# Output bias and second input summed by a transfer, instead of a bias matmul, for groups 6 to 15

**Profiler page.** The page is one execution under the profiler, slowest core; times in us unless marked ns, Lnnn a source line. Parts: engine busy times, 40 slices in busy tenths (PEclk is TensorE's granted clock), DMA queues, the critical chain, the costliest instruction groups (busy, mean ns, idle before and its releaser), DMA issues.

```text
span 264.4 us, 8126 instructions; the slowest of 8 cores (263.0 to 264.4 us)
## 1 busy us (share of the span) xinstructions
PE 210.8 (80%) x1962; PEld 145.0 (55%) x1962; DVE 218.7 (83%) x901; ACT 202.7 (77%) x543; POOL 171.0 (65%) x364
## 2 busy tenths in 40 slices
PE   0005764977999999899889999999999987777881
PEld 0002222436999999376766666766666644433440
DVE  2788999788767573876889999999999999989775
ACT  1299979865277888658979989999989988766672
POOL 8943111637999963602326787797787787787883
PEclk9999999599999999999999999999999999999999
DMA  6936611386656761594000110111100111110012
GB/s 131 289 122 174 167 27 25 33 224 177 173 167 187 201 202 52 149 306 183 1 4 1 43 41 4 41 46 40 43 29 15 41 41 43 40 43 12 31 42 79
DMA packets 16642, 24.27 MB, mean 92 GB/s; under 512 B 7318, under 2 KB 8020, under 8 KB 16595
## 3 DMA queue, kind: packets, MB, share of 16 engines
q1 hardware_dynamic: 16595, 23.74, 31.2%
HBM read 19.01 MB, written 4.72 MB: 90 GB/s over the span
## 4 chain that ended last, share of the span: by engine, by line
PE 37%; DVE 30%; issue 18%; ACT 6%; DMA 3%; POOL 2%; DVEq 1%; SPq 1%; ACTq 0%; POOLq 0%
PE PS L1464 7%; PE PS L1466 6%; PE PS L1465 6%; DVE work L1284 6%; DVE stats L1045 4%; DVE work L1154 4%; PE PS L1418 4%; DMA hs<-xb 3%; PE PS L1427 2%; PE PS L1386 2%; PE PS L1400 2%; DVE XN L1094 1%; PE PS L1353 1%; PE PS L1354 1%; DVE stats L1213 1%
## 5 line engine op out<-in xcount | busy, mean ns | idle before, releaser
L895 ACT ACTIVATE work<-PS,wsel 128x128 f32<-128x128 f32 x256 | 79.3, 384 | 13.9 <-PE PS L1466 13.7
L1284 DVE SCALAR_TENSOR_TENSOR work<-PS,wsel,work 128x128 f32<-128x128 f32 x192 | 65.2, 340 | 8.4 <-PE PS L1466 2.0
L1464 PE MATMUL PS<-weh,XN 128*128 128x384 f16 (+1 forms) x128 | 44.9, 351 | 10.1 <-DVE work L1284 5.0
L1466 PE MATMUL PS<-weh,XN 128*128 128x384 f16 (+1 forms) x128 | 45.0, 352 | 0.0
L1465 PE MATMUL PS<-wel,XN 128*128 128x384 f16 (+1 forms) x128 | 45.0, 351 | 0.0
L1386 PE MATMUL PS<-toep,XN 128*128 128x112 f16 x768 | 43.6, 220 | 1.4 <-DVE XN L1094 1.4
L1386 PEld LDWEIGHTS PS<-toep,XN 128*128 128x128 f16 x768 | 43.3, 98 | 1.6 <-issue 1.6
L680 POOL TENSOR_TENSOR work<-work 128x512 f32<-128x512 f32 x31 | 39.5, 1275 | 3.2 <-ACT work L895 3.2
L913 ACT ACTIVATE work<-XN,nmr,rstd 128x127 f32<-128x127 f32 x64 | 28.8, 530 | 0.0
L1464 PEld LDWEIGHTS PS<-weh,XN 128*128 128x128 f16 x128 | 12.4, 97 | 28.6 <-issue 23.8
L1353 PE MATMUL PS<-XN,perm 128*128 128x512 f16 x36 | 18.6, 516 | 11.7 <-DVE XN L1089 8.4
(11 more groups left out here) (158 smaller groups left out, 541.0 us busy)
## 6 DMA issues: line engine op xcount, KB each, us to landing
toep<-tap_table SPq DMA_DIRECT2D x64, 128.0 KB, 3.2
hs<-xb SPq DMA_DIRECT2D x9, 512.0 KB, 6.1
XN<-xt SPq DMA_DIRECT2D x8, 512.0 KB, 10.3
y<-work SPq DMA_DIRECT2D x15, 256.0 KB, 2.0
tap_table<-work SPq DMA_DIRECT2D x32, 16.0 KB
raw<-expert_w SPq DMA_DIRECT2D x1, 448.0 KB
wlast<-expert_w SPq DMA_DIRECT2D x1, 448.0 KB, 4.7
hs<-xb SPq DMA_DIRECT2D x1, 320.0 KB, 3.7
```

The costliest lines, as they stand in the source:

```text
L895: ins = a.activation(ys[:, r, e * C:(e + 1) * C], PY[2 * (r % 2) + 1][:, e * C:(e + 1) * C], ACT.Copy, scale=wsel[:, n % TD, r, DV + e:DV ...
L1284: v.scalar_tensor_tensor(out=acc[:, n % OD, r], in0=PY[2 * (r % 2)][:, e * C:(e + 1) * C], scalar=wsel[:, n % TD, r, e:e + 1], in1=acc[:, ...
L1464: p.matmul(bank, hi, wh[s], start=True, stop=False)
L1466: ins = p.matmul(bank, lo, wh[s], start=False, stop=True)
```

**Timings so far.**

- median of 3 runs: 266.48 us (265.77 to 267.41)
- the profiled execution's own time: 265.94 us
- its span, slowest core: 264.4 us
- spans of all cores: 263.0 to 264.4 us
- granted TensorE clock, cores: 0.972 to 0.987
- busy: PE: 210.8 us (80%)
- busy: DVE: 218.7 us (83%)
- busy: ACT: 202.7 us (77%)
- busy: POOL: 171.0 us (65%)

**Reference program.**

```python
# layer 0
u = ln(x)                                  # over channels
h = gated 7x7 circular convolutions of u, then an 8-step scan in log space
x = x + (h @ W_out + b_out)                # b_out: 128 values, one per channel
t = ln(x)
p, i = top2(softmax(t @ router_w + router_b)); p = p / sum(p)
x = x + sum over the 2 chosen experts of p * (t @ expert_w[e] + expert_b[e])
```

**Modification.**

`SUMMED = 3`: the first three loads (groups 0 to 5) stay as they were. For the five others, SyncE loads `b_out`, repeated on every partition and pixel, to the place of the input (`bias_in`), and GpSimd issues a transfer of the input with `accum_op=ADD` onto it (`x2_in`), at step `16 n - 116` of each even group `n` from 6. `project` leaves out the bias matmul from group 6, and the first `wf` matmul of each tile starts its sum.

```diff
+        SUMMED = 3
+        bias_in = [sem(f"bias_in{i}") for i in range(XLOADS)]
-        PROJ_COPY = 90
+        PROJ_COPY, ADD_INPUT = 90, 116
-        TURNS = range(-TURN_H, (Q + 2) * R * QUARTERS)
+        TURNS = range(-max(TURN_H, ADD_INPUT), (Q + 2) * R * QUARTERS)
+        def xt_step(k):
+            return xt[:, k * LSTEPS * R:(k + 1) * LSTEPS * R].rearrange("p (s r) c -> p s r c", r=R)
...
-            for k in range(XLOADS):
-                sp.dma_start(xin[:, k * LSTEPS:(k + 1) * LSTEPS],
-                             xt[:, k * LSTEPS * R:(k + 1) * LSTEPS * R].rearrange("p (s r) c -> p s r c", r=R))\
-                  .then_inc(x2_in[k], 16)
+            for k in range(SUMMED):
+                sp.dma_start(xin[:, k * LSTEPS:(k + 1) * LSTEPS], xt_step(k)).then_inc(x2_in[k], 16)
+            for k in range(SUMMED, XLOADS):
+                b_rows = bass.AP(tensor=b_out.tensor, offset=0, ap=[[0, 128], [0, LSTEPS * R], [1, C]])
+                sp.dma_start(xin[:, k * LSTEPS:(k + 1) * LSTEPS].rearrange("p s r c -> p (s r) c"), b_rows)\
+                  .then_inc(bias_in[k], 16)
...
+            def add_input(n):
+                k = n // LSTEPS
+                if n % LSTEPS == 0 and k >= SUMMED:
+                    g.wait_ge(bias_in[k], 16)
+                    g.dma_start(xin[:, k * LSTEPS:(k + 1) * LSTEPS], xt_step(k), accum_op=ALU.add).then_inc(x2_in[k], 16)
...
-            pieces = ((minus_mean, MINUS), ...
+            pieces = ((add_input, ADD_INPUT), (minus_mean, MINUS), ...
...
-                p.matmul(PW, ones3[:, :], brow[:, :].unsqueeze(1).broadcast_to([128, R, C]), start=True, stop=False)
+                bias = n < SUMMED * LSTEPS
+                if bias:
+                    p.matmul(PW, ones3[:, :], brow[:, :].unsqueeze(1).broadcast_to([128, R, C]), start=True, stop=False)
                 for r in range(R):
-                    ins = p.matmul(PW[:, r], hT[:, r], wf[:, :], start=False, stop=r == R - 1)
+                    ins = p.matmul(PW[:, r], hT[:, r], wf[:, :], start=not bias, stop=not bias or r == R - 1)
```

More of the change, by code:

```diff
@@ L726, in _ @@
             g.memset(xc[:, :, :, C - 1:C], 1.0).then_inc(ones_ready, 1)
-            pieces = ((minus_mean, MINUS), (mean_root, MEAN_ROOT), (share_sum, SHARE_SUM), (residual, RESIDUAL), (fix_corner, FIX), (spread, SPREAD), (spread_sum, SPREAD_SUM),
+            pieces = ((add_input, ADD_INPUT), (minus_mean, MINUS), (mean_root, MEAN_ROOT), (share_sum, SHARE_SUM), (residual, RESIDUAL), (fix_corner, FIX), (spread, SPREAD), (spread_sum, SPREAD_SUM),
                       (final, FINAL))
```

**Outcome.** New time over old: 1.151, so slower.

The changed kernel takes 306.41 us (305.93 to 306.92, 4 runs) against 266.2 us (265.77 to 267.41, 4 runs): 1.151 times as long, interval 1.148 to 1.154. The profiled execution took 306.4 us; its slowest core, core 0, has a span of 304.7 us, and the spans of the others are 290.2 to 303.1 us. The mean granted clocks are 0.906 to 0.950.

The account below looks back on a forecast made before the run. TensorE was taken to set the pace, VectorE close behind; of at most 2.2 us from ten bias matmuls about 1.2 us were counted, with added transfers fitting in, giving 265.3 us, range 263.5 to 267.4.

Parts of the forecast that it names:

- all should land before they are needed, during the ramp: Bias loads of 512 KB, like an input load of 10.3 us with eight queued, were to land in time during the ramp.
- The strongest way to the other side: Adding transfer takes some 15 us, VectorE waits about 2 us at five pairs: about 275 us; slower by over 1% had 0.16.
- The gain that was counted: In groups 6 to 15, about 1.2 us of the 2.2 us that ten bias matmuls take on TensorE.
- The bound of 2.2 us: Ten bias matmuls at 0.22 us of the chain each: at most 2.2 us leave TensorE.
- the first step: In groups 6 to 15 TensorE, busy 7.91 of 8 us, sets the pace, a group every 7.97 us.
- GpSimd's share: Issuing one transfer per two groups costs GpSimd 1 to 1.5 us each, within about 1.4 us free per 8 us.
- the adding transfer's fit into the 13 us: Issued 13 us before the sum that reads it, an adding load on a nearly empty queue should fit; plain took 10.3 us.

**Why the prediction was wrong.**

**The main cause.** The change is 40 us slower because its five bias loads read the one 512 B row of `b_out` 5120 times. Such pieces came through one every 14 ns in all, 37 GB/s, for 71.8 us, and what was queued on the same transfer engines came late: the adding input transfers and blocks of instructions. With the same loads reading rows of their own, everything else as in the change, the kernel took 266.76 us (one run). With the source widened to eight copies side by side it took 267.58 us (4 runs). With the adding turned into overwriting it stayed at 305.88 us (one run).

**How it became 40 us.** On the slowest core TensorE stood still for 22.1 us and 13.5 us in the middle of a sum, with no wait in the program, until a 16 KB block had come through the instruction queue. That is 35.6 us of the 41.7 us by which the span of this core grew (304.7 against 263.0 us). VectorE's sums with the input, set against those of the same core before, show the rest: 1.9 us were lost before the first stop, 1.9 us beside it and 2.2 us beside the second. The granted clock, which had fallen to 0.50 (1.2 GHz) in the empty stretches, was 0.74 on average in the 8 us after the first and 0.82 in the 8 us after the second. That the block held TensorE's instructions is inferred from time: on all eight cores TensorE went on 1.3 to 1.5 us after the block. That the stops vanish with another source address is shown. On three cores the first stop was only 7 us, and VectorE then waited 9.5 to 9.7 us for the adding transfer (on one of them once more, 8.3 us); their spans are 290.2 to 295.5 us.

**Step that failed: "all should land before they are needed, during the ramp".** The forecast gave the bias loads no cost at all. It took them for ordinary loads because they had the size of an input load, which lands in 10.3 us with eight queued. It had a row of the very kind before it, a 64 KB load of the repeated `b_out` in 4.3 us, and read it as a sign of speed. That load has 128 pieces; the change has 5120. At the measured 14 ns a piece the first is 1.8 us and the second 72 us. By this estimate most of the 4.3 us is not the rate, and it hid the rate. Even so, 4.3 us for 128 pieces scales to 172 us at most for 5120, and that row was a warning. They took 19.9 to 52.5 us to land and ran until 186 us, far behind the ramp. That they land before they are needed did come true in the letter: GpSimd waited 17 ns for each. What had been put at nothing was what such loads do to the other traffic, and that was the 40 us.

**The strongest way to the other side named a wrong step.** It was that the adding transfer itself takes 15 us, that VectorE waits for it, and that this costs 10 us. Adding is not slow to land when nothing is in its way: 5.4 us with the fast source, so it fits as the forecast assumed. The danger lay in the plain loads ahead of it, and they cost four times as much.

**The gain that was counted.** Ten bias matmuls at 0.22 us were to bring 1.2 of 2.2 us. Left out alone, with nothing added, they brought nothing: 266.44 us, ratio 1.0025 (1.0007 to 1.0043). The bound of 2.2 us held, and TensorE's work in 8 us did fall from 7.91 to 7.70 us. What failed was the first step, that TensorE sets the pace because it is busy 7.91 of 8 us and the chain runs through it. VectorE was at 7.84 us and ScalarE at 7.36 us plus a wait of 0.3 us. VectorE also waited for next to nothing: 0.7 us in 64 us, with and without the bias matmuls. The chain is followed back through one of several engines that are late together. The saving turned into a wait of TensorE for ScalarE, 2.4 us over eight groups.

**What stays open** is which coupling holds a group at 7.97 us. With half of VectorE's sum taken away as well the kernel took 266.4 us, so VectorE's work alone is not the answer. ScalarE's logarithm one step later removed both the 0.3 us waits, and left 266.97 us. The two together weren't tried.

**What held.** GpSimd's share: 0.85 us for each transfer (1 to 1.5 us were estimated), in its free time. The bound on the gain. And the adding transfer's fit into the 13 us between its issue and the sum that reads it, once the source was not the one row.

**What to carry to other kernels.**

A load whose source repeats must be costed by how often it reads the same few hundred bytes, not by its size: take the rate from the nearest such row, times the number of pieces, and widen the source to some KB, or to a row for each partition, if it is much. Queued slow pieces delay everyone who uses the transfer engines, down to the instructions of an engine that waits for no data; an engine that stops in the middle of a sum, with "issue" as releaser, was the sign here. And where three engines have 7.4 to 7.9 us of work in 8, try the removal alone first: a matmul less may only become a wait.

**What the runs showed of the hardware.**

- Rate by the stretch of HBM that the pieces read, 118 to 124 us (the fifth at 124 to 128 us):

| source of the 2.62 MB | pieces | GB/s | kernel, us |
|---|---|---|---|
| one row, 512 B | 5120 of 512 B | 37 | 306.4 |
| two rows within 1.5 KB | 5120 of 512 B | 37 | 302.4 |
| 4 KB, eight copies side by side | 640 of 4 KB | 147 | 267.6 |
| eight rows within 8 KB | 5120 of 512 B | 137 | 268.2 |
| 128 rows, 64 KB, each read eight times a load | 5120 of 512 B | 292 | 274.3 |
| 3072 rows, each read once or twice | 5120 of 512 B | 271 | 266.8 |

  The rate rises with the width of the stretch, in steps. The windows are short: from 124 to 128 us the 4 KB source moved 274 GB/s. Where the stretch is wider each row is also read fewer times, and these runs do not part the two; but two rows in place of one, half the reads of each, changed nothing. What in the memory sets the rate was not measured, nor whether the eight cores add to each other's load. The kernel times of the second to the fifth line include the making of the copies.
- The busy share of the transfer engines does not tell whether they are held up. Cores 0 and 1 of the changed kernel, in the same 8 us, with the same loads and the same rate (the last two numbers are the share and the GB/s):

```profile
118.00:126.00 8.00, 6.77 (x48) 5.38 (x47) 5.42 (x22) 6.51 (x18) 1.51 (x7) 1.00 0.12 39
118.00:126.00 8.00, 6.76 (x54) 5.36 (x53) 5.20 (x21) 6.84 (x18) 1.71 (x8) 1.00 1.02 39
```

  A piece is listed at 25 ns (median) on core 0 and at 192 ns on core 1, while one came every 13 ns over 16 engines on both, which is 208 ns an engine. The rate tells it, not the share.
- With a share of 0.12 on core 0, the adding transfer issued at 129.8 us landed 29.7 us later, and no q8 block started between 103 and 154 us. The Trainium skill (DMA: Bandwidth & Descriptors, Queues, rings and completion order) says that a transfer engine takes turns between the queues it has work for. By that alone one would expect a 16 KB block to get its turn soon; in this case's trace it came 35 us later than in the kernel before (154.9 against 119.8 us on core 0), and the measurement decides.
- Adding costs the transfer engines twice the time of overwriting: the 640 pieces of 4 KB of GpSimd's queue took 5.1% of 16 x 304.7 us, 0.39 us each, and 2.6% of 16 x 304.2 us, 0.20 us each, when they overwrote.
